# Which waits stand at the head of a Mamba kernel, and whether delta and u or the diagonals are built first

**Profiler page.** One profiled execution on the slowest core, in us unless ns is written; L12 is line 12 of the kernel. 1 busy time (PEld: TensorE's weight loads), 2 busy tenths in 40 slices (PEclk: granted clock), 3 DMA queues, 4 the chain that ended last, 5 costly groups with the idle time before them and its releaser, 6 DMA issues.

```text
span 3721.8 us, 119840 instructions
## 1 busy us (share of the span) xinstructions
PE 3463.1 (93%) x52062; PEld 1575.3 (42%) x52062; DVE 3257.1 (88%) x3103; ACT 2588.3 (70%) x3896; POOL 1783.3 (48%) x1563
## 2 busy tenths in 40 slices
PE   5999999999999999999599999999999999999997
PEld 3545555454555546555332323323233232332322
DVE  5898989988998998998599797997979979799796
ACT  4665757666575766656259598695986959769598
POOL 4787878878788887878131210312103121031210
PEclk8999999999999999999799999999999999999999
DMA  3543544453454544435260601506025060250600
GB/s 97 137 121 101 150 111 134 114 138 111 109 145 111 138 111 127 127 99 144 74 88 2 90 26 32 84 2 91 25 34 82 2 91 24 36 80 2 91 13 13
DMA packets 145232, 307.76 MB, mean 83 GB/s; under 512 B 24484, under 2 KB 64068, under 8 KB 144452
## 3 DMA queue, kind: packets, MB, share of 16 engines
q1 hardware_dynamic: 144708, 300.10, 35.6%
HBM read 230.68 MB, written 35.13 MB: 71 GB/s over the span
## 4 chain that ended last, share of the span: by engine, by line
PE 21%; ACT 11%; DVE 9%; issue 9%; DMA 1%; SPq 0%; ACTq 0%; DVEq 0%; POOL 0%
ACT probs L1548 10%; PE ps L1338 7%; PE ps L1323 5%; DVE neg_max L1662 2%; PE ps L1373 2%; PE ps L1440 2%; PE ps L1284 1%; PE ps L1353 1%; PE ps L1385 1%; DVE acc L1814 1%; DVE att L1721 1%; DVE acc L1802 1%; DVE x1T L1644 1%; DVE acc L1747 1%; DVE x1T L1642 1%
## 5 line engine op out<-in xcount | busy, mean ns | idle before, releaser
L350 POOL TENSOR_TENSOR z<-z,c_rep 128x1024 f32<-128x1024 f32 x512 | 1412.4, 2769 | 332.7 <-DVE z L867 324.3
L1548 ACT ACTIVATE probs<-ps,e_scale 128x512 f32<-128x512 f32 x2048 | 1243.5, 697 | 108.5 <-PE ps L1323 106.9
L867 DVE TENSOR_TENSOR_SCAN z<-dA,ps 128x1024 f32<-128x1024 f32 x512 | 1157.5, 2277 | 133.8 <-PE ps L408 84.3
L1662 DVE TENSOR_REDUCE neg_max<-ps 128x1 f32<-128x1024 f32 x1024 | 1189.8, 1217 | 39.5 <-PE ps L1284 38.7
L708 ACT ACTIVATE dA<-rep,a_rep 128x1024 f32<-128x1024 f32 x512 | 565.4, 1142 | 216.0 <-DVE z L867 212.8
L408 PEld LDWEIGHTS ps<-diag,u_t 64*64 64x64 f32 x32768 | 532.2, 135 | 389.8 <-issue 389.1
L1323 PE MATMUL ps<-q_st,k_st 50*128 50x512 f16 x2048 | 638.8, 384 | 31.5 <-ACT probs L1548 27.8
L408 PE MATMUL ps<-diag,u_t 64*64 64x64 f32 x32768 | 599.4, 222 | 59.9 <-DVE z L867 40.7
L1338 PE MATMUL ps<-probs,v_h 128*32 128x256 f32 x8192 | 648.5, 391 | 0.6 <-ACT o_sb L1555 0.6
L1284 PE MATMUL ps<-k_st,q_st 48*128 48x512 f16 x2048 | 604.6, 383 | 7.1 <-DVE neg_max L1662 6.1
L427 PE MATMUL ps<-z,eye 128*64 128x512 f32 x2048 | 507.6, 615 | 3.1 <-POOL z L350 2.7
(11 more groups left out here) (187 smaller groups left out, 3080.0 us busy)
## 6 DMA issues: line engine op xcount, KB each, us to landing
c_rep<-c_scratch SPq DMA_DIRECT2D x512, 256.0 KB, 4.0
rep<-delta SPq DMA_DIRECT2D x128, 256.0 KB, 4.5
q_st<-qk_halves SPq DMA_DIRECT2D x192, 128.0 KB, 10.1
k_st<-qk_halves SPq DMA_DIRECT2D x192, 128.0 KB, 10.9
qk_halves<-qk_parts SPq DMA_DIRECT2D x32, 512.0 KB, 11.1
x_nat<-in_x SPq DMA_DIRECT2D x9, 1024.0 KB, 7.9
x_rows<-x_nat SPq DMA_DIRECT2D x9, 1024.0 KB, 6.7
xT<-in_xT SPq DMA_DIRECT2D x8, 1024.0 KB, 7.7
```

The costliest lines, as they stand in the source:

```text
L350: pool.tensor_tensor(z[:, k % ZR, :], z[:, k % ZR, :], c_rep[:, slot, :], ALU.mult).then_inc(s_zc, 1)
L867: dve.tensor_tensor_scan(z[:, k % ZR, :], dA[:, k % AR, :], pair(1 + k % 2), 0.0, ALU.mult, ALU.add).then_inc(s_z, 1)
L1548: act.activation(probs[:, kt, half * HALF:(half + 1) * HALF], ps[:, ring_bank(("probs", h, 2 * kt + half)), :], ACT.Exp, scale=e_scale[:, ...
L1662: dve.tensor_reduce(neg_max[:, h % 2, qt:qt + 1], pair(qt % 2), AX.X, ALU.max, negate=True).then_inc(s_mx, 1)
```

**Timings so far.**

| what | value |
|---|---|
| median of 3 runs | 3724.51 us (3722.86 to 3724.78) |
| the profiled execution | 3723.65 us, span 3721.8 us |
| busy share of PE, DVE, ACT, POOL | 93%, 88%, 70%, 48% |
| busy time of PE, DVE from 0 to 13 us | 0.00 us, 0.00 us |
| busy time of PE, DVE from 47 to 60 us | 0.00 us, 8.94 us |
| mean granted clock of PE, 47 to 60, 60 to 66, 66 to 74, 74 to 82, 82 to 90 us | 0.61, 0.50, 0.71, 0.80, 1.00 |
| ACT: `one + exp` into `sp_w`, start and length | 47.17 us, 1.15 us |
| DVE: `log_error`, start and length (one of two such steps before delta) | 55.29 us, 1.22 us |
| DVE: sum into `delta`, start and length | 57.88 us, 1.23 us |
| PE: turning of u, ACT: copy into `u_t`, start and length | 60.42 us, 1.97 us; 62.42 us, 1.02 us |
| PE: first two dBx (128 matmuls), start and length | 63.59 us, 3.61 us |
| ACT: second dA of batch 0 waited for the DMA of `rep` until | 66.08 us |
| issue of the w_conv load and its landing after that | 2.96 us, 6.4 us |

**Computes.**

```python
hs, res = split(hidden_states @ w_in.T)
hs = silu(causal_conv(hs, w_conv))                   # 4 taps, per channel
dt, Bm, Cm = split(hs @ w_xproj.T)                   # 64, 16, 16 columns
delta = softplus(dt @ w_dt.T + b_dt)
dA = exp(delta * A)                                  # A = -exp(A_log)
dBx = (delta * hs) * Bm                              # u = delta * hs
z = dA * z + dBx                                     # over time, for 16 states
y = sum_n(z * Cm) + hs * D
out = (y * silu(res)) @ w_out.T
```

**Patch.** The loads of the weights are no longer waited for as a whole at the head of PE and DVE. The convolution's weights get a semaphore of their own and are loaded third. PE waits for the rest after its first projection, DVE after its share of the first convolution. In the first batch DVE builds delta and u ahead of all four parts of the diagonals, in place of between the second and the third.

```diff
+        s_wc = sem("conv_weights_loaded")
...
-        WEIGHTS = 16 * (4 + 2 + 1 + QS * QN + 1 + M)
+        WEIGHTS = 16 * (3 + 2 + 1 + QS * QN + 1 + M)
...
             load_w_hs()
+            sp.dma_start(w_conv[:, :, :], d["w_conv"]).then_inc(s_wc, 16)
             sp.dma_start(w_res[:, :, :], ...).then_inc(s_w, 16)
             sp.dma_start(w_xp[:, :, :], ...).then_inc(s_w, 16)
-            sp.dma_start(w_conv[:, :, :], d["w_conv"]).then_inc(s_w, 16)
...
             def first_conv():          # GpSimd
                 m = POOL_M
+                pool.wait_ge(s_wc, 16)
...
             def prologue():            # PE
                 pe.wait_ge(s_xt, 16)
                 pe.wait_ge(s_wh, 16)
                 for m, bank in enumerate((6, 2, 4, 0)):
                     for half in range(2):
                         in_proj(w_hs, xT, m, bank, half, s_ih)
+                pe.wait_ge(s_w, WEIGHTS)
                 for n, m in enumerate(X_ORDER):
                     x_proj(0, n, m)
...
-            pe.wait_ge(s_w, WEIGHTS)
             prologue()
...
         def _(dve):
-            dve.wait_ge(s_w, WEIGHTS)
-            dve.wait_ge(s_const, CONSTS)
+            dve.wait_ge(s_wc, 16)
...
             for n in range(M - 1):
                 first_conv(n)
-            make_diag(0, 0)
-            make_diag(0, 1)
+            dve.wait_ge(s_w, WEIGHTS)
+            dve.wait_ge(s_const, CONSTS)
             log_error(0, 0)
             relu_less_error(0, 0)
             make_delta(0, 0)
             make_u(0, 0)
-            make_diag(0, 2)
-            make_diag(0, 3)
+            for part in range(4):
+                make_diag(0, part)
```

**After the run.** About level: a run takes 0.26% less time than it did.

The changed kernel took 3712.68 us (median of 22 runs, 3705.84 to 3728.40), the kernel before 3723.69 us in its 22 (3710.84 to 3734.12). The ratio is 0.9974 with a 95% interval of 0.9964 to 0.9983, which is 9.7 us less (6.3 to 13.4). The ratio is taken over all the runs and is not that of the two medians, which lie 11.0 us apart. Single executions of one kernel lie up to 23 us apart here, so the times alone can't split a gain of this size; the two traces show where it arises.

A forecast was written before the change was run, and what follows sets the result against it. The first batch's prologue, a step-after-step chain with no units to cover it, was taken as the bound. The head's 5.9 us plus the order's 3.6, less 0.5 for PE's clock, gave 3715.5 us, range 3712.5 to 3719.

The forecast's parts named there:

- The head: Start of the first batch's prologue: PE, idle to 13.06 us, needs only xT and w_io and starts about 5.9 us sooner.
- a shift of the whole chain: First batch's prologue: the 5.9 us from PE's earlier start carries through the whole chain up to the softplus.
- The order: DVE in the first batch: u ends 7 us sooner, the first scan moves from 66.04 to 62.4, 3.6 us sooner.
- PE's clock: PE idles longer between first and third dBx; the low clock may last into the fourth unit's projection, costing 0.5 us.
- The feared loss in the units: The scans start sooner, but the low clock holds for units more, or another wait gives back what the order won.
- The way to the other side: Low clock or another wait in the units, and a later w_io, eat all the gain: 3726 us; slower has chance 0.02.

**Why the prediction was right.**

The main cause of the 9.7 us is that the first batch's prologue, a chain that nothing covers, became shorter, above all at its head: PE starts 5.9 us sooner, because it no longer waits for weights that it doesn't use yet. With that part alone, and DVE in its old order, the kernel took 8.2 us less (2.6 to 13.8). The second part, DVE's new order, brings the first scan forward by another 3.8 us; how much of that stays to the end is not shown.

**The head: forecast 5.9 us, measured 5.9 where PE starts and 5.55 where x_dbl is copied.** PE had waited to 13.06 us for the last small load of the dt bias, and now waits to 7.17 for the weights it multiplies by. With this part alone the first scan came 5.55 us sooner. ACT and GpSimd, which still wait for all loads, begin their share of the convolution at 16.07 and 17.24 us, behind the end of their own preparations (15.79 and 15.49), so this never became the bound.

**The step that was off: "a shift of the whole chain".** It was no even shift. In the kernel before, the first projection's weight loads came every 0.85 us until 19.2 us, for 6.1 us, and then every 0.43; in the changed kernel they came every 0.85 us from 7.17 to 10.66, for 3.5 us. DVE's convolution therefore began 7.29 us sooner (19.94 to 12.65). Then the last part of the x_dbl projection, behind two gaps of PE, took 5.37 us in place of 3.67, at a mean granted clock of 0.72 from 31 to 37 us, and the lead shrank to 5.55. The term was worth 0.35 us less than forecast.

Which of the two courses a run takes is not made by the change: the changed kernel with the old order on DVE, and the changed kernel with two parts of the diagonals moved behind the first scans, give PE the same instructions, and had 5.35 and 3.67 us there, and the kernel before with the new order alone had 5.37. In the trace with 3.67 the slow start lasted 6.1 us, as before the change, and there the shift was even: 6.04 us where PE starts, 6.12 at the convolution, 6.10 at the copy of x_dbl. The loads that run beside the first products are not what slows them: from 17.0 to 18.2 us, with the DMA engines idle, the kernel before still loaded weights every 0.85 us, and the changed one loaded them every 0.43 us from 13 to 15 us with the DMA engines 79% busy. The Trainium skill ("TensorE: Matmul & The Clock Gate", "What's actually happening") says that the moment of the rise varies from run to run, by half a microsecond either way, with where in the monitor's cycle the first product lands. That it varies these traces bear out; the difference between 3.5 and 6.1 us is larger than the page has it, and the measurement decides. The granted clock itself reads 1.00 in both stretches, so that it is the clock that makes them slow is inferred from the durations; its column doesn't show it.

**The order: forecast 3.6 us, measured 3.8.** From the copy of x_dbl to the first scan it was 24.11 us, and is 20.32. Moved back by the head's 5.55 us, u (delta times hs) ended at 53.5 us, where 53.3 was forecast. The four diagonals, forecast at 8.98 us, took 8.89 and ended as the first scan began. DVE's work behind the convolution now begins 6.52 us after the copy of x_dbl, with an error step that waits for `sp_w`, one plus the exponential in the softplus; it had begun 8.95 us after it, with diagonals that waited for `b_t`. These 2.43 us, the 1.27 us of waiting for dA (the scan's factor, from ACT) that became work, and 0.1 us of shorter steps are the 3.8. That u is 7 us sooner and the scan under 4 is because half of the diagonals, 4.5 us, changed sides, from ahead of delta to behind u. With two of the four parts moved behind the first scans, the first scan came 17.28 us after the copy, so in the changed kernel the diagonals do hold it back.

**PE's clock: forecast 0.5 us lost, measured 0.62, and in part by luck.** The lead fell from 9.34 us at the first scan to 8.72 at the fourth. The mechanism is the one named: the second dBx (PE's product that a scan takes in) is done early now, PE is idle for 4.23 us (1.76 before) until the first scan frees its buffer, and the mean granted clock was 0.50, that is 1.2 GHz, from 61 to 67 us. The third dBx and the projection behind it took 0.83 and 0.30 us longer than before; 0.51 us came back, as the third dBx followed the start of the first scan by 2.42 us in place of 2.93. With PE's gaps filled by products of no use the clock stayed at 2.4 GHz from 43 to 61 us and the wait ahead of the fourth scan, 3.30 us, was gone. But the wait of 2.85 us in the kernel before was for the most part this too: with the early start alone, where the clock happened to be up (0.95 from 61 to 67 us), it was 0.46. So the low clock made some 2.4 us of this wait before the change and 2.8 after it. The forecast took the low clock of one trace as given; against a trace of the kernel before with the clock up, the same term would have been near 3 us, an estimate from these waits.

**The sum.** 5.55 + 3.79 - 0.62 = 8.72 us at the fourth scan, and 9.7 us (6.3 to 13.4) over all the runs, against a forecast of 9.0. The median of the changed kernel, 3712.68 us, is 2.8 us under the time forecast and just inside its range of 3712.5 to 3719. The feared loss in the units did not come. The way to the other side, at 3726 us, would have needed a later `w_io`; its load took 5.8 us as before. That the two profiled spans differ by 9.0 us is luck in part, since the lead was between 7.4 and 12.1 us at the copies of x_dbl in between.

**What stays open: what the order is worth in the whole kernel.** With the early start alone, in the old order, the lead over the kernel before was already 7.93 us at the fourth scan, 7.9 to 11.8 at the copies of x_dbl of the later batches, and 9.3 at the last scan, where the changed kernel had 8.5. Beside that trace the new order gains 3.8 us at the first scan, 0.8 at the fourth, and nothing that can be seen at the end of the Mamba phase. With the order alone the way from the copy of x_dbl to the fourth scan was 3.3 us shorter than before, and the kernel took 3.4 us less, with an interval that reaches from 8.6 less to 1.9 more. So the earlier first scan is shown, and a lasting gain from it isn't. Between the traces the lead wanders by some us in the long middle, and no experiment here isolates that: with two parts of the diagonals moved behind the first scans the kernel is 3.3 us ahead of the changed one after sixteen units, beyond its earlier copy of x_dbl, but 7.8 us ahead at the last norm.

**What to carry to other kernels.**

A wait for all loads at the head of an engine costs the time between the load it needs and the last small one behind it; look for a first instruction whose releaser in the trace is a tensor that it doesn't read. When work is reordered on one engine, count what still stands between the moved result and the consumer on that same engine: u came 7 us sooner, the first scan 3.8, and once the early start was there the fourth scan only 0.8. And in a chain of short steps, PE's clock is a term of its own, which can be larger than the change: compare stages from a common moment (here the copy of x_dbl), not from the start of the span.

**What the runs showed of the hardware.**

The granted clock read 1.00 from 13 to 19.2 us in the kernel before, and from 7 to 12.5 us in the changed one, while the first weight loads of PE came 0.85 us apart, and 0.43 later: in the first stretch of these executions the column doesn't show the slow beginning, and the durations do. Over the six traces that beginning lasted 3.4 to 6.1 us. The same PE instructions took 5.35 us in one kernel's trace and 3.67 in another's. Eighteen products without use, 16.6 us of PE's time in gaps, held the clock at 2.4 GHz from 43 to 61 us, where the other five traces have means of 0.50 to 0.69, and the critical path came out shorter, not longer.
